# Ternary weight rounding of a second layer moved from ScalarE and VectorE to GpSimd, with its transposes spread over the steps of a GRU scan

**Trace summary.** One profiled execution on the slowest core, in us unless ns is written; L12 is line 12 of the kernel. 1 busy time (PEld: TensorE's weight loads), 2 busy tenths in 40 slices (PEclk: granted clock), 3 DMA queues, 4 the chain that ended last, 5 costly groups with the idle time before them and its releaser, 6 DMA issues.

```text
span 580.4 us, 24009 instructions
## 1 busy us (share of the span) xinstructions
PE 455.7 (79%) x9740; PEld 369.5 (64%) x9740; DVE 436.9 (75%) x2313; ACT 300.4 (52%) x1317; POOL 89.2 (15%) x196
## 2 busy tenths in 40 slices
PE   2000775754979999999999999999999999977762
PEld 2000564544669877977886887788779778866641
DVE  4999989998887688668758856875886687557543
ACT  4169886663456455544544554454455445444423
POOL 2040000010030006003200600330060032002002
PEclk9555556555655555555555555555555555555556
DMA  8404100000000000000000000000000000000000
GB/s 299 173 1 149 69 2 1 3 1 1 3 3 3 3 3 5 2 13 3 4 3 12 5 3 11 4 3 3 12 4 4 12 4 3 3 12 3 4 11 9
DMA packets 8327, 12.56 MB, mean 22 GB/s; under 512 B 764, under 2 KB 6936, under 8 KB 8216
## 3 DMA queue, kind: packets, MB, share of 16 engines
q1 hardware_dynamic: 8072, 10.50, 5.3%
q10 hardware_dynamic: 144, 0.52, 0.3%
HBM read 9.98 MB, written 1.05 MB: 19 GB/s over the span
## 4 chain that ended last, share of the span: by engine, by line
PE 65%; DVE 19%; ACT 9%; issue 5%; DMA 1%; POOL 1%; SPq 1%; POOLq 0%; DVEq 0%; ACTq 0%
PE pk L928 35%; PE psA L830 8%; PE psA L769 7%; PE psA L698 4%; DVE pk L1382 3%; DVE hpart L1387 3%; ACT rrow L629 3%; ACT cnt_sb L515 2%; PE psB L702 2%; PE psB L804 2%; PE psB L887 1%; ACT zrow L631 1%; ACT wq L506 1%; PE psB L795 1%; DVE mxa L1052 1%
## 5 line engine op out<-in xcount | busy, mean ns | idle before, releaser
L928 PE MATMUL pk<-hpart,whi 128*128 128x4 f16 (+1 forms) x5120 | 227.1, 168 | 0.0
L928 PE MATMUL pk<-hpart,wlo 128*128 128x4 f16 x3072 | 188.1, 169 | 23.1 <-DVE hpart L1387 19.2
L928 PEld LDWEIGHTS pk<-hpart,wlo 128*128 128x128 f16 x3072 | 144.0, 105 | 87.3 <-DVE hpart L1387 85.1
L928 PEld LDWEIGHTS pk<-hpart,whi 128*128 128x128 f16 x5120 | 195.8, 103 | 0.0
L629 ACT ACTIVATE rrow<-pk 128x8 f32<-128x8 f32 x256 | 46.6, 182 | 132.2 <-PE pk L928 130.6
L1382 DVE TENSOR_TENSOR_SCAN pk<-rrow,pk 128x24 f32<-128x24 f32 x256 | 54.3, 212 | 72.6 <-ACT rrow L629 60.8
L631 ACT ACTIVATE zrow<-pk 128x16 f32<-128x16 f32 x256 | 49.4, 193 | 73.1 <-DVE pk L1382 72.6
L1387 DVE TENSOR_TENSOR_SCAN hpart<-zrow,pk 128x24 f16<-128x24 f32 x256 | 52.1, 203 | 27.5 <-ACT zrow L631 27.0
L698 PE MATMUL psA<-onesb,hit 128*128 128x1 bf16 x512 | 30.2, 169 | 46.0 <-DVE hit L1098 45.9
L830 PE MATMUL psA<-x1buf,wih 128*128 128x128 f32 x184 | 63.9, 457 | 0.5 <-DVE x1buf L1424 0.5
L698 PEld LDWEIGHTS psA<-onesb,hit 128*128 128x128 bf16 x512 | 23.6, 107 | 51.1 <-issue 43.6
(11 more groups left out here) (249 smaller groups left out, 730.1 us busy)
## 6 DMA issues: line engine op xcount, KB each, us to landing
w_g<-in_L_ffn_w_gate_dram SPq DMA_DIRECT2D x2, 1024.0 KB, 6.1
w_u<-in_L_ffn_w_up_dram SPq DMA_DIRECT2D x2, 1024.0 KB, 7.3
w_d<-in_L_ffn_w_down_dram SPq DMA_DIRECT2D x2, 1024.0 KB, 7.6
xs<-in_x_dram SPq DMA_DIRECT2D x4, 256.0 KB, 6.4
out_dram<-res SPq DMA_DIRECT2D x32, 32.0 KB, 1.6
whh<-in_L_cond_W_hh_dram SPq DMA_DIRECT2D x1, 768.0 KB, 9.7
wih<-in_L_cond_W_ih_dram SPq DMA_DIRECT2D x1, 768.0 KB, 10.9
cond_bc<-in_cond_dram ACTq DMA_DIRECT2D x1, 512.0 KB, 5.7
```

Of the source, the lines that this page charges most:

```text
L928: mm = nc.tensor.matmul(o, lhsT, rhs, start=False, stop=(last is not None and k == KC - 1), skip_group_check=True)
```

**Starting point.**

| what | value |
|---|---|
| median of 3 runs | 581.14 us (580.72 to 581.19) |
| the profiled execution's own time | 582.16 us |
| its span in the profile | 580.4 us |
| PE busy | 455.7 us (79%) |
| DVE busy | 436.9 us (75%) |
| ACT busy | 300.4 us (52%) |
| POOL busy | 89.2 us (15%) |
| chain that ended last, by engine | PE 65%, DVE 19%, ACT 9%, issue 5%, POOL 1% |

**Computes.**

```python
def weight_quant(w):
    wf = w.astype(jnp.float32)
    s = 1.0 / jnp.clip(jnp.mean(jnp.abs(wf)), EPS, None)
    return (jnp.clip(jnp.round(wf * s), -1.0, 1.0) / s).astype(w.dtype)

x = x + _L0_ffn_ref(_L0_cond_ref(fside, cond[:, None, :], x, 2560), w_gate0, w_up0, w_down0)
x = x + _L1_ffn_ref(_L1_cond_ref(cond, x, W_ih, W_hh, b_ih, b_hh), w_gate1, w_up1, w_down1, ln_weight)

# _L1_cond_ref, one of 256 sequential steps
gi = x @ W_ih + b_ih
gh = h @ W_hh + b_hh
r = sigmoid(i_r + h_r); z = sigmoid(i_z + h_z)
n = tanh(i_n + r * h_n)
h_new = (1.0 - z) * n + z * h
```

**Change tried.** GpSimd makes both the magic sum and the rounding of every chunk: chunks 0 to 7 ahead of its part of `ffn0`, chunks 8 to 11 behind it. `w1q` has eight buffers, laid over two tensors that are free by then (`khi` and the buffer of the absolute values, `wabs`). TensorE transposes six at a time in steps 7 to 11, two in step 12, one in each of the steps 18 to 29, and four in step 30; the mask transposes, one batch in each of steps 28 to 31 before, are now one in step 30 and three in step 31. Two chunks share a PSUM bank, in halves. VectorE keeps only the copies out of PSUM, at the places that `W1_DVE` lists (key: twice the step, plus one for the late slot).

```diff
+W1_BUF = 8
-        w1q = sb("w1q", [P, 2, 512], BF16)
+        w1q = [t[:, 512 * n:512 * n + 512] for t in (khi[:, :, :].rearrange("p b r -> p (b r)").bitcast(BF16), wabs) for n in range(4)]
-        W1_STEP = [9, 10, 11, 12, 13, 16, 17, 18, 19, 20, 22, 24]
-        w1_bank = [(psA_bank if c < 5 else psB_bank)[c % 2] for c in range(12)]
+        W1_PE = {7: (0, 6), 8: (6, 12), 9: (12, 18), 10: (18, 24), 11: (24, 30), 12: (30, 32), 30: (44, 48)}
+        W1_PE.update({u: (14 + u, 15 + u) for u in range(18, 30)})
+        W1_DVE = {20: 0, 21: 1, 22: 2, 25: 3, 26: 4, 27: 5, 28: 6, 29: 7, 43: 8, 51: 9, 59: 10, 61: 11}
+        w1_bank = [psB_bank[0]] * 2 + [psB_bank[1]] * 2 + [psA_bank[0]] * 2 + [psA_bank[1]] * 2 + [psB_bank[1]] * 2 + [psB_bank[0]] * 2
...
+            def w1_round(c):
+                if not c:
+                    pool.wait_ge(wsc_ok, 1)
+                if c:
+                    pool.wait_ge(w1q_ok, c)
+                nc.gpsimd.tensor_scalar(w1m[:, :], w1[c // 4][:, 512 * (c % 4):512 * (c % 4) + 512], wsc[:, c // 4:c // 4 + 1], MAGIC,
+                                        ALU.mult, ALU.add).then_inc(w1m_ok, 1)
+                pool.wait_ge(w1m_ok, c + 1)
+                if c >= W1_BUF:
+                    pool.wait_ge(w1t_ps, c - W1_BUF + 1)
+                nc.gpsimd.tensor_scalar(w1q[c % W1_BUF], w1m[:, :], -MAGIC, 1.0, ALU.add, ALU.min).then_inc(w1q_ok, 1)
...
+                else:
+                    for c in range(8):
+                        w1_round(c)
                 if ffn0:
                     ffn0_scale(tile)
                     ffn0_dequant(tile, 0)
                     ffn0_dequant(tile, 1)
+                if not ffn1:
+                    for c in range(8, 12):
+                        w1_round(c)
...
-            def act_w1(u):
-
-                if u in W1_STEP:
-                    c = W1_STEP.index(u)
-                    act.wait_ge(wsc_ok, 1)
-                    wait(act, w1q_ok, c)
-                    nc.scalar.activation(w1m[:, :], w1[c // 4][:, 512 * (c % 4):512 * (c % 4) + 512], ACT.Identity,
-                                         bias=magic[:, :], scale=wsc[:, c // 4:c // 4 + 1]).then_inc(w1m_ok, 1)
...
             def pe_w1(u):
-                if u - 2 in W1_STEP:
-                    c = W1_STEP.index(u - 2)
-                    pe.wait_ge(w1q_ok, c + 1)
-                    for i in range(4):
-                        src = wchunk_src(w1q[:, c % 2, :], c // 4, 0, i)
-                        mm = nc.tensor.transpose(w1_bank[c][:, 64 * i:64 * i + 64].bitcast(BF16), src, identb[:, :])
-                    mm.then_inc(w1t_ps, 1)
-                if u >= STEPS - B:
-                    if u == STEPS - B:
-                        pe.wait_ge(w1t_ok, 12)
-                    mask_transpose(1, u - (STEPS - B))
+                for i in range(*W1_PE.get(u, (0, 0))):
+                    c = i // 4
+                    if i % 4 == 0:
+                        pe.wait_ge(w1q_ok, c + 1)
+                        if c == 4:
+                            pe.wait_ge(inter_ok, 8)
+                        if c in (9, 11):
+                            pe.wait_ge(w1t_ok, c)
+                        if c in (8, 10):
+                            pe.wait_ge(iqT_ok, 4)
+                        if c == 10:
+                            pe.wait_ge(x1_ok, 2)
+                    src = wchunk_src(w1q[c % W1_BUF], c // 4, 0, i % 4)
+                    mm = nc.tensor.transpose(w1_bank[c][:, 256 * (c % 2) + 64 * (i % 4):256 * (c % 2) + 64 * (i % 4) + 64].bitcast(BF16),
+                                             src, identb[:, :])
+                    if i % 4 == 3:
+                        mm.then_inc(w1t_ps, 1)
+                if u == STEPS - 2:
+                    pe.wait_ge(w1t_ok, 10)
+                    mask_transpose(1, 0)
+                if u == STEPS - 1:
+                    for b in range(1, B):
+                        mask_transpose(1, b)
...
             def dve_w1(u, mid):
 
-                if mid and u - 1 in W1_STEP:
-                    c = W1_STEP.index(u - 1)
-                    dve.wait_ge(w1m_ok, c + 1)
-                    if c >= 2:
-                        dve.wait_ge(w1t_ps, c - 1)
-                    v.tensor_scalar(w1q[:, c % 2, :], w1m[:, :], -MAGIC, 1.0, ALU.add, ALU.min).then_inc(w1q_ok, 1)
-                if not mid and u - 2 in W1_STEP:
-                    c = W1_STEP.index(u - 2)
+                if 2 * u + (not mid) in W1_DVE:
+                    c = W1_DVE[2 * u + (not mid)]
                     dve.wait_ge(w1t_ps, c + 1)
-                    v.tensor_scalar(wchunk_dst(w1T[c // 4], c // 4, c % 4), w1_bank[c][:, 0:256].bitcast(BF16)
+                    v.tensor_scalar(wchunk_dst(w1T[c // 4], c // 4, c % 4), w1_bank[c][:, 256 * (c % 2):256 * (c % 2) + 256].bitcast(BF16)
                                     .rearrange("p (a b) -> p a b", a=(2 if c < 8 else 4)), -1.0, None, ALU.max).then_inc(w1t_ok, 1)
```

More of the change, by code:

```diff
@@ L653, in act_block @@
                         act_ffn(u, blk - 1)
-                    else:
-                        act_w1(u)
             for half in range(2):
@@ L789, in pe_ffn0 @@
                         pe.wait_ge(iq_ok, tile * 2 + 1)
+                    if tile == 1:
+                        pe.wait_ge(w1t_ok, 2 if u == 13 else 4)
                     for c in range(2) if u == 13 else range(2, 8):
@@ L817, in pe_gi @@
                             if nblk == 1:
-                                pe.wait_ge(w1t_ok, 5)
+                                pe.wait_ge(w1t_ok, 8)
                         if j < 2 and nblk > 1:
```

**Predicted.** The prediction took block 0's recurrence through TensorE, ScalarE and VectorE as the bound, with all later blocks following. It summed 581.1 - 4.6 (removed excess) + 2.4 (VectorE waits) = 578.9 us, range 576.6 to 580.9.

**After the run.** Run time stayed within half a per cent, down by 0.19%.

The changed kernel took 579.69 us (median of 19 runs, 578.4 to 580.02), the kernel before 580.9 us on the same chips (19 runs, 579.34 to 581.48). The ratio is 0.9981, with a 95% interval of 0.9974 to 0.9988: 1.2 us between the medians, 1.1 us by the ratio. The forecast was 578.9 us, 2.2 us faster.

A forecast was written before the change was run, and what follows sets the result against it.

The forecast's parts named there:

- The recurrence sets the end in block 0, and a step has a floor of 1.57 us: Block 0: steps wait for TensorE, ScalarE, VectorE in turn; 32 steps at 1.57 us take 50.24 us, excess 5.05 us.
- The change removes 4.6 us: Block 0: taking magic sums and rounding off the recurrence's engines removes 4.6 us of the 5.05 us excess.
- One transpose fits into a gap with an input-gate product: Block 0 steps: one transpose of about 0.11 us goes into a gap with room for about that.
- Sixteen GpSimd operations at 1.03 us end just in time, near 164 us: Block 0: GpSimd's sixteen operations take 16.5 us from about 145 us, just finished when the block scales are due.
- the strongest way to a slower kernel: GpSimd operations take 1.3 us, scaling starts 3 us late, stall 2 us, VectorE waits 4 us: 582.5 us; slower 0.08.
- VectorE waits 2.4 us for GpSimd in ties and selections: Block 0, about 145 to 164 us: six VectorE operations between scans wait 0.4 us each, costing 2.4 us.
- The forecast's own example: Before the change, a VectorE rounding begun under GpSimd's two products took 1.23 us, ending 0.3 us after them.

**Why the direction was right and the gain half as large.**

Main cause: GpSimd's rounding of a 128x512 chunk takes 1.92 us, so the eight chunks that stand ahead of the activation scaling end at 168.0 us, 3.9 us after VectorE has the block scales ready (164.05 us). Two consecutive steps, which together take 3.13 us without this lateness, take 6.50: in the first TensorE waits for the last rounded chunk (1.74 us), in the second VectorE waits for the scaled activations and then takes 1.18 instead of 0.41 us to clamp them beside GpSimd (1.62 us together). With two of the eight chunks left out on GpSimd the kernel took 576.2 us instead of 579.69, and both steps fell to 1.57 us. With the same weights computed by a shorter GpSimd instruction (the minimum moved into VectorE's copy, 1.49 us instead of 1.92) it took 575.9 us, and both steps took 1.57 us.

A second part of the measured 1.2 us was not forecast at all: the blocks behind the changed one have fewer long steps, three instead of six, worth about 1.0 us between the two profiled executions. It is taken up at the end of this part.

Point by point:

- **The recurrence sets the end in block 0, and a step has a floor of 1.57 us.** Right. With the early GpSimd work left out, block 0 took 50.46 us, 31 of 32 steps at 1.56 to 1.60 and the first at 1.71. The first step is long in every kernel here, so the forecast's 32 x 1.57 = 50.24 us was slightly too low.
- **The change removes 4.6 us.** Right: block 0 took 55.29 us before and 50.46 with the early GpSimd work left out, so 4.83 us were removable. In the changed kernel itself steps 13 to 29 gave what was counted: seven steps fell from 1.89 or 1.90 us to 1.57 or 1.58, and two with mask transposes from 1.68 to 1.57.
- **One transpose fits into a gap with an input-gate product.** Right. With the twelve single transposes put back into three groups of four (one run), exactly those three steps rose from 1.57 to 1.89 or 1.90 us, and block 0 by 0.91 us.
- **Sixteen GpSimd operations at 1.03 us end just in time, near 164 us.** This is the step that failed. By the forecast's own numbers sixteen begun at 145 us end at 161.5, or near 163 with 0.1 us for each hand-over, so it left about 1 us of slack. The 1.03 us was taken from GpSimd's scaling of the same size, which is another instruction, with two inputs. The magic sum takes 0.70 us, the rounding 1.92, a pair with its hand-over 2.8 us, and eight pairs 23.2 us (144.78 to 168.0) instead of 16.5. The forecast named such lateness as the strongest way to a slower kernel, with operations of 1.3 us and a stall of 2 us, and put nothing for it into its sum; the stall was 6.50 - 3.13 = 3.37 us (2.66 in another execution with the same eight roundings, whose block 0 began 0.5 us later). The "Trainium skill", on the page "GPSIMD Engine Reference", section "Performance versus the Vector engine", puts a tight GpSimd loop over 512 elements at 769 ns; the 0.62 and 0.70 us of multiply and add agree roughly, while the 1.92 us here are 2.5 times that, and the measurement decides.
- **VectorE waits 2.4 us for GpSimd in ties and selections.** Right in kind, wrong in size and in part in place. The forecast had six waits of 0.4 us. The steps grew by about 0.94 us (0.15 in step 1, 0.45 in step 4, 0.34 in step 9, against the same steps with no early GpSimd work). Step 9 has neither a tie nor a selection: there a small VectorE instruction over 128x32 elements (`ms`) took 0.59 us instead of 0.18. It ended at 163.24 us, and the magic sum beside it at 163.21. Of two pairs of selections only the first was longer. The sum of the waits is much the same in other executions, with other instructions hit: 0.72 us with GpSimd's rounding as a single subtraction, 1.00 us with it as a multiplication and an addition. Of the four ties of the profiled execution one was longer, 0.60 us against 0.46. A tie that began at 150.31 us took 0.47 us in the middle of a GpSimd rounding (148.90 to 150.87 us) and was not held to its end. The Trainium skill's page "SBUF — State Buffer", section "Who interferes with whom", has it that a VectorE instruction with two inputs in that memory contends with a GpSimd instruction that reads it; the pair of selections at 154.11 us, 0.93 us instead of 0.47, agrees; the tie at 150.31 us, which also reads two inputs, shows no such contention. The forecast's own example holds: a VectorE rounding or clamp that begins beside a GpSimd product ends 0.3 us after it (before: 166.62 against 166.33 us; after: 170.84 against 170.56).

In block 0 the two errors have opposite signs: 3.4 us of stall that was not counted, and 1.5 us too much of contention. Together they would leave 0.3 us of the forecast's 2.2, and block 0 became 0.47 us shorter (54.82 against 55.29), so the working was much further off there than the total.

The rest lies outside what the forecast reasoned about. The profiled executions differ by 2.5 us: 0.38 before block 0 (its start lay between 147.03 and 147.68 us in the seven kernels with the change), 0.47 in it and 1.68 in the seven later blocks. The profiled execution of the kernel before was 1.3 us above its median, so this split doesn't carry over to the medians' 1.2 us as it stands. But 0.99 of the 1.68 us are the single long steps, and these are no accident of an execution: the changed kernel and the six variants of it that were run have all three at the same places, on two chips. The kernel before has six at other places; only one execution of it was profiled, so whether its six are fixed too isn't shown. In all of these steps VectorE pauses for 0.2 to 0.3 us, and a packet of an instruction transfer lands on DMA queue q14. The twelve roundings taken off VectorE shorten its program ahead of these blocks, and the six variants leave the number of its instructions as it is. That fits pauses that hang on the place in VectorE's program, but no run moved them on purpose, and their cause stays open. So the direction was forecast for a reason that holds in block 0, while a part of the measured gain, up to about 1 us, may be the luck of where these pauses fell.

**What to carry to other kernels.**

When work moves to an idle engine, ask what that engine has to deliver next and when: here 3.9 us of lateness cost 3.4 us, and ending 6 us ahead of the moment of need brought nothing. Take the duration of the moved instruction from a row with the same pair of operations, not only the same size; where none exists, time each form once in a place that nothing waits for. Before a step is filled to its last 0.1 us, measure what one more piece costs: one transpose in the gap was free, four cost 0.32 us. And when a gain is about 1 us in 580, compare the steps outside the changed part one by one as well: here they moved by more than the changed block.

**What the runs showed of the hardware that was not expected.**

- GpSimd's two-operation instruction over 128x512 float32 has a fast pair and slow ones among those run: multiply and add 0.62 us (0.70 with a scale from memory), add and minimum 1.92, add and add 1.93, a single addition 1.49, a single minimum 1.51. The output type makes no difference: 1.92 us into bfloat16 and into float32. Writing a subtraction as "times 1, plus minus the constant" made it 0.87 us shorter.
- VectorE's copy of 512 bfloat16 elements out of PSUM took 0.41 us with one operation and with two.
- GpSimd's instructions are longer beside some of VectorE's as well. The first magic sum took 0.96 us and the first rounding 2.19, beside the last rank scans; the third magic sum took 0.94 us beside a tie that kept its 0.46. Undisturbed ones took 0.70 and 1.92.
- A VectorE clamp or rounding of 512 elements (normally 0.41 us) that begins while GpSimd multiplies two inputs ends 0.27 to 0.29 us after GpSimd: it took 1.23 and 1.06 us in the kernel before, 1.18 after, and 0.56 with GpSimd's rounding as a single subtraction, where it began 0.3 us ahead of GpSimd's end (166.85 against 167.14 us).
- VectorE paused for 0.2 to 0.3 us at fixed places of the program. Three steps were longer in the same places in all seven kernels with the change, each with an instruction packet on queue q14.
